# Row-pair sums in two buffers, their wide add on VectorE, and split x in two planes

**Profiler page.** One profiled execution on the slowest core, in us unless ns is written; L12 is line 12 of the kernel. 1 busy time (PEld: TensorE's weight loads), 2 busy tenths in 40 slices (PEclk: granted clock), 3 DMA queues, 4 the chain that ended last, 5 costly groups with the idle time before them and its releaser, 6 DMA issues.

```text
span 276.2 us, 5204 instructions
## 1 busy us (share of the span) xinstructions
PE 256.0 (93%) x1200; PEld 211.8 (77%) x1200; DVE 234.7 (85%) x386; ACT 183.2 (66%) x332; POOL 162.0 (59%) x472
## 2 busy tenths in 40 slices
PE   1729999999999999999999999999999999999955
PEld 1527788988888888888888888888887888888633
DVE  4997889999999989899999999998887787786861
ACT  6615778777777787787776778766555466556434
POOL 0853991949495857717654446660057777877720
PEclk9956999999999999999999999999999999999988
DMA  6804333333333334333333113300000010110104
GB/s 182 297 0 149 117 119 115 114 116 115 114 114 124 141 144 143 131 116 115 116 114 112 57 61 111 114 1 0 1 2 0 1 38 0 40 38 0 39 2 152
DMA packets 7041, 23.95 MB, mean 87 GB/s; under 512 B 1136, under 2 KB 1648, under 8 KB 7024
## 3 DMA queue, kind: packets, MB, share of 16 engines
q1 hardware_dynamic: 7024, 23.76, 25.1%
HBM read 21.66 MB, written 2.10 MB: 86 GB/s over the span
## 4 chain that ended last, share of the span: by engine, by line
PE 83%; DVE 6%; POOL 5%; POOLq 2%; issue 2%; DMA 1%; ACT 0%; SPq 0%; DVEq 0%
PE D L339 9%; PE D L340 9%; PE D L341 9%; PE G L339 9%; PE U L340 9%; PE G L340 9%; PE U L339 9%; PE G L341 9%; PE U L341 9%; POOL w_raw L1029 3%; POOL acc L1033 2%; POOLq L1020 1%; DMA acc<-xT 1%; PE OB L341 1%; PE OB L339 1%
## 5 line engine op out<-in xcount | busy, mean ns | idle before, releaser
L555 ACT ACTIVATE g<-G 128x512 f32<-128x512 f32 x110 | 65.9, 599 | 68.1 <-PE G L341 51.8
L804 DVE TENSOR_TENSOR g<-g,U 128x512 f32<-128x512 f32 x110 | 75.4, 686 | 27.4 <-PE U L341 22.8
L979 POOL CAST xg<-x_hl 128x64 fp32r x256 | 73.7, 340 | 32.7 <-issue 32.7
L789 DVE TENSOR_TENSOR a_lo<-g,a_hi 128x512 fp32r<-128x512 f32 x110 | 79.3, 721 | 0.2
L540 ACT ACTIVATE a_hi<-g 128x512 fp32r<-128x512 f32 x110 | 68.7, 624 | 10.2 <-DVE g L804 10.2
L1029 POOL TENSOR_TENSOR w_raw<-y 128x32 f32 x128 | 36.8, 325 | 28.6 <-DVE y L818 17.2
L784 DVE TENSOR_TENSOR w_lo<-w_raw,w_hi 128x512 fp32r<-128x512 f32 x62 | 44.0, 709 | 0.0
L535 ACT ACTIVATE w_hi<-w_raw 128x512 fp32r<-128x512 f32 x69 | 43.0, 623 | 0.0
L339 PE MATMUL D<-a_hi,w_hi 128*128 128x512 f32 (+1 forms) x92 | 33.4, 364 | 0.0
L340 PE MATMUL D<-a_lo,w_hi 128*128 128x512 f32 (+1 forms) x92 | 32.9, 358 | 0.0
L341 PE MATMUL D<-a_hi,w_lo 128*128 128x512 f32 (+1 forms) x92 | 32.8, 357 | 0.0
(11 more groups left out here) (191 smaller groups left out, 486.7 us busy)
## 6 DMA issues: line engine op xcount, KB each, us to landing
w_raw<-skill_w SPq DMA_DIRECT2D x23, 768.0 KB, 4.3
acc<-xT SPq DMA_DIRECT2D x8, 256.0 KB, 5.7
out_dram<-w_raw SPq DMA_DIRECT2D x8, 256.0 KB, 2.0
w_raw<-shared_w SPq DMA_DIRECT2D x3, 256.0 KB, 4.4
cond_er<-condT SPq DMA_DIRECT2D x16, 4.0 KB
const_sb<-const SPq DMA_DIRECT2D x1, 216.0 KB, 4.9
const_sb<-const SPq DMA_DIRECT2D x1, 195.5 KB, 2.5
lora_raw<-lora_w SPq DMA_DIRECT2D x1, 192.0 KB, 6.4
```

Source lines behind the costliest of these rows:

```text
L555: act.activation(g[(ring + j) % NB][:], G[j % 2][:], ACT.Gelu_apprx_tanh).then_inc(gelu_done, 1)
L789: dve.tensor_tensor(a_lo[a][:], g[a][:], a_hi[a][:].bitcast(f32), ALU.subtract).then_inc(alo_done, 1)
L804: dve.tensor_tensor(g[a][:], g[a][:], U[j % 2][:], ALU.mult).then_inc(mul_done, 1)
L979: last = pool.tensor_copy(x[:, :, i * S:(i + 1) * S], flat[:, ds(row[i], 2 * S)].rearrange("p (k s) -> p k s", s=S))
```

**Old kernel.**

| | before |
|---|---|
| time, median of 3 runs | 277.56 us (276.89 to 277.97) |
| profiled execution, its span | 276.2 us |
| PE busy (x1200 matmuls) | 256.0 us, 93% |
| DVE busy | 234.7 us, 85% |
| ACT busy | 183.2 us, 66% |
| POOL busy | 162.0 us, 59% |

**Reference program.**

```python
def _L0_cond_ref(x, router_logits, skill_gate, skill_up, skill_down, shared_gate, shared_up, shared_down):
    rw = softmax(router_logits)
    w, sel = top_k(rw, 2)                       # 2 of 8 experts for each of 128 batch rows
    w = w / w.sum(axis=-1, keepdims=True)
    ...
    # out[b] = sum over the two chosen experts e: w[b, e] * mlp(x[b], gate[e], up[e], down[e])
    out = out + _gemma_mlp(x, shared_gate, shared_up, shared_down)
    return out

def _gemma_mlp(x, gate_w, up_w, down_w):        # 128 -> 512 -> 128
    return (gelu(x @ gate_w) * (x @ up_w)) @ down_w

def _L1_cond_ref(x, w, W_base, b_base, As, Bs):
    out = x @ W_base.T + b_base
    h = einsum('btc,erc->bter', x, As)
    return out + 2.0 * einsum('bter,eor,be->bto', h, Bs, w)

x = x + _L0_cond_ref(x, cond_8, ...)            # x is (128, 32, 128) float32
x = x + _L1_cond_ref(x, cond_8, ...)
```

**Patch.** The sums of pairs go into two buffers in turn, `pair[0]` and `pair[1]`, and the second buffer takes the place of one of five output buffers. GpSimd sums the rows of the eight tiles one after the other, in the order of the second layer, in code written out for each tile in place of two loops; from the third tile on it waits until the tile two before has been added. The wide add of 512 columns is VectorE's, as `add_pairs`: in the first step of units 26 to 30 for tiles 2 to 6, after the second step of unit 30 for tile 0, and after that unit for tiles 1 and 7. `x_hl` has all high parts in one plane and all low parts in another, where before the two parts of a row stood side by side; the splits, the gather and the shared units' matmuls read and write it so.

```diff
@@ -109,7 +109,7 @@
 
 
         acc = sb("acc", [P, B * S])
-        x_hl = sb("x_hl", [P, B, 2, S], f32r)
+        x_hl = sb("x_hl", [P, 2, B * S], f32r)
         y = sb("y", [P, SLOTS * S])
         w_raw = [sb(f"w_raw{i}", [P, WC]) for i in range(2)]
         w_hi = [sb(f"w_hi{i}", [P, WC], f32r) for i in range(2)]
@@ -132,7 +132,8 @@
         h_lo = sb("h_lo", [P, N], f32r)
 
 
-        pair, *out_sb = (w[:, i * N:(i + 1) * N] for w in w_raw for i in range(3))
+        *pair, out_0, out_1, out_2, out_3 = (w[:, i * N:(i + 1) * N] for w in w_raw for i in range(3))
+        out_sb = (out_0, out_1, out_2, out_3)
         OUTS = len(out_sb)
 
         const_sb = sb("const_sb", [P, C_END])
@@ -379,7 +380,7 @@
                     rhs = (x[:, 0, :], x[:, 1, :])
                     pe.wait_ge(half_gathered if this == "h" else full_gathered, number(v, this))
                 else:
-                    rhs = tuple(x_hl[:, ds(t * T, T), k, :] for k in range(2))
+                    rhs = tuple(x_hl[:, k, ds(t * N, N)] for k in range(2))
                 for j in range(steps_of(this)):
                     q = first_step(v, this) + j
                     first = isinstance(v, int) and q < 2
@@ -511,8 +512,7 @@
             def split_x(t):
 
                 act.wait_ge(x0_in if t == 0 else x_in[t - 1], 16)
-                act.activation(x_hl[:, t * T:(t + 1) * T, 0, :],
-                               acc[:, t * N:(t + 1) * N].rearrange("p (b s) -> p b s", s=S), ACT.Copy
+                act.activation(x_hl[:, 0, t * N:(t + 1) * N], acc[:, t * N:(t + 1) * N], ACT.Copy
                                ).then_inc(x_hi_done, 1)
 
 
@@ -569,7 +569,7 @@
             def split_z(n, t, out, reused=False):
 
                 if isinstance(t, int) and t < FIRST:
-                    act.wait_ge(pairs_added, LAST + t)
+                    act.wait_ge(pairs_added, LORA_ORDER.index(t) + 1)
                 else:
                     act.wait_ge(y_done, t + UNITS + 1)
                 if reused:
@@ -602,7 +602,7 @@
             def tables():
 
                 act.wait_ge(tables_done, 1)
-                act.activation(slot_i[:], HB[0:1, 0:SLOTS], ACT.Copy, scale=float(2 * S))
+                act.activation(slot_i[:], HB[0:1, 0:SLOTS], ACT.Copy, scale=float(S))
                 act.activation(pos_i[:].rearrange("p b k -> p k b"),
                                D[1][0:1, 0:K * B].rearrange("p (k b) -> p k b", k=K), ACT.Copy,
                                scale=float(S)).then_inc(tables_ready, 1)
@@ -700,9 +700,9 @@
             def split_x(t, done):
 
                 dve.wait_ge(x_hi_done, t + 1)
-                dve.tensor_tensor(x_hl[:, t * T:(t + 1) * T, 1, :],
-                                  acc[:, t * N:(t + 1) * N].rearrange("p (b s) -> p b s", s=S),
-                                  x_hl[:, t * T:(t + 1) * T, 0, :].bitcast(f32), ALU.subtract).then_inc(done, 1)
+                c = slice(t * N, (t + 1) * N)
+                dve.tensor_tensor(x_hl[:, 1, c], acc[:, c], x_hl[:, 0, c].bitcast(f32), ALU.subtract
+                                  ).then_inc(done, 1)
 
             split_x(0, x0_lo_done)
 
@@ -824,8 +824,14 @@
 
                 dve.wait_ge(down_done, v + 1)
                 if not (isinstance(v, int) and v < FIRST):
-                    dve.wait_ge(pairs_added, TILES if t == TILES - 1 else t - FIRST + 1)
+                    dve.wait_ge(pairs_added, LORA_ORDER.index(t) + 1)
                 dve.tensor_tensor(acc[:, cols(t)], D[par][:], acc[:, cols(t)], ALU.add).then_inc(y_done, 1)
+
+            def add_pairs(t):
+
+                n = LORA_ORDER.index(t)
+                dve.wait_ge(pair_done, n + 1)
+                dve.tensor_tensor(acc[:, cols(t)], acc[:, cols(t)], pair[n % 2], ALU.add).then_inc(pairs_added, 1)
 
             def split_z(n, t, out, z_high):
                 dve.wait_ge(zhi_done, n + 1)
@@ -904,7 +910,7 @@
 
                 n, t = v - 26, v - 24
                 between = [(0, split_h, (n - 1, h_lo[:], h_hi[:], HB))] if n > 0 else []
-                between += [(1, finish_shared, (v - 1, 1 - par, t)),
+                between += [(0, add_pairs, (t,)), (1, finish_shared, (v - 1, 1 - par, t)),
                             (2, split_z, (n, t, z_lo[par][:], z_hi[par][:]))]
                 return dict(between=between, after_step=[(3, weigh_h, (n, t, HB))])
 
@@ -912,12 +918,14 @@
                 unit(v, v % 2, caught_up=0, **lora_steps(v, v % 2))
                 catch_up(v)
             last = lora_steps(30, 0)
-            last["after_step"] = [(2, split_z, (5, 0, TAIL[5][0][1], TAIL[5][0][0]))]
+            last["after_step"] = [(1, add_pairs, (0,)), (2, split_z, (5, 0, TAIL[5][0][1], TAIL[5][0][0]))]
             unit(30, 0, caught_up=0, **last)
             catch_up(30)
 
+            add_pairs(1)
             weigh_h(4, 6, HB)
             split_z(6, 1, TAIL[6][0][1], TAIL[6][0][0])
+            add_pairs(7)
             finish_shared(30, 0, 7)
             split_h(4, h_lo[:], h_hi[:], HB)
             weigh_h(5, 0, TAIL[5][1][0])
@@ -953,9 +961,8 @@
 
             for t in range(1, TILES - 1):
                 pool.wait_ge(x_hi_done, t + 1)
-                pool.tensor_tensor(x_hl[:, t * T:(t + 1) * T, 1, :],
-                                   acc[:, t * N:(t + 1) * N].rearrange("p (b s) -> p b s", s=S),
-                                   x_hl[:, t * T:(t + 1) * T, 0, :].bitcast(f32), ALU.subtract
+                c = slice(t * N, (t + 1) * N)
+                pool.tensor_tensor(x_hl[:, 1, c], acc[:, c], x_hl[:, 0, c].bitcast(f32), ALU.subtract
                                    ).then_inc(x_lo_done, 1)
 
             pool.wait_ge(tables_ready, 1)
@@ -971,13 +978,11 @@
                     pool.wait_ge(up_done, first_step(after, its) + steps_of(its))
                 _, row = nc.values_load_multi_w_load_instructions(
                     slot_i[0:1, ds(first_slot(v, kind), rows(kind))], engines=[ENG.Pool],
-                    min_val=0, max_val=(B - 1) * 2 * S,
-                    skip_runtime_bounds_check_because="the slots hold 64 times a batch row's number")
-                flat = x_hl[:].rearrange("p b k s -> p (b k s)")
+                    min_val=0, max_val=(B - 1) * S,
+                    skip_runtime_bounds_check_because="the slots hold 32 times a batch row's number")
                 x = xg_half if kind == "h" else xg[buf]
                 for i in range(rows(kind)):
-                    last = pool.tensor_copy(x[:, :, i * S:(i + 1) * S],
-                                            flat[:, ds(row[i], 2 * S)].rearrange("p (k s) -> p k s", s=S))
+                    last = pool.tensor_copy(x[:, :, i * S:(i + 1) * S], x_hl[:, :, ds(row[i], S)])
                 last.then_inc(half_gathered if kind == "h" else full_gathered, 1)
 
             def split_down(v):
@@ -1013,7 +1018,7 @@
                 gather(v + 1, "f", 0, after=v - 1, its="f")
             gather(24, "f", 1, after=22, its="f")
 
-            def combine(t, before):
+            def add_rows(t, n):
 
                 flat = pos_i[:].rearrange("p b k -> p (b k)")
                 for h in range(2):
@@ -1021,24 +1026,18 @@
                         flat[0:1, ds(t * K * T + h * T, T)], engines=[ENG.Pool],
                         min_val=0, max_val=(SLOTS - 1) * S,
                         skip_runtime_bounds_check_because="the positions are 32 times a slot's number")
-                    if h == 0:
-
+                    if h == 0 and n == 0:
                         pool.wait_ge(y_done, FIRST + UNITS)
+                    if h == 0 and n >= 2:
+                        pool.wait_ge(pairs_added, n - 1)
                     for i in range(T // 2):
                         c = (h * T // 2 + i) * S
-                        last = pool.tensor_tensor(pair[:, c:c + S], y[:, ds(at[2 * i], S)],
+                        last = pool.tensor_tensor(pair[n % 2][:, c:c + S], y[:, ds(at[2 * i], S)],
                                                   y[:, ds(at[2 * i + 1], S)], ALU.add)
                 last.then_inc(pair_done, 1)
-                pool.wait_ge(pair_done, before + 1)
-                pool.tensor_tensor(acc[:, cols(t)], acc[:, cols(t)], pair, ALU.add
-                                   ).then_inc(pairs_added, 1)
-                pool.wait_ge(pairs_added, before + 1)
-
-            with pool.Fori(FIRST, TILES - 1) as t:
-                combine(t, t - FIRST)
-            with pool.Fori(0, FIRST) as t:
-                combine(t, t + LAST - 1)
-            combine(TILES - 1, TILES - 1)
+
+            for n, t in enumerate(LORA_ORDER):
+                add_rows(t, n)
 
 
 _OUT = "out_dram"
```

**Outcome.** Change in run time: -1.1%.

| | before | after |
|---|---|---|
| time, median of 4 runs each | 277.32 us (276.89 to 277.97) | 274.19 us (272.71 to 276.27) |
| ratio, 95% interval | | 0.9891 [0.9858, 0.9924] |
| profiled execution, span | 276.2 us | 273.3 us |
| last `finish_shared` starts at | 264.40 | 260.51 |
| from there to the end of the span | 11.8 us | 12.8 us |

What follows compares the result with a forecast made beforehand. TensorE was taken to bound most of the span, GpSimd the end; 2.2 us from an earlier last `finish_shared` plus half of 1.8 us of clock gain made 3.1 us, from 277.56 to 274.5 us, range 272.3 to 276.7 us.

Steps and rivals of the forecast that it cites:

- What ends the new chain: Kernel's end: VectorE's add in unit 30's first step, ending about 251.2, releases tiles 1 and 7; last `finish_shared` 262.2, not 264.40.
- the forecast 10.3: GpSimd's last stretch after the release: tile 1's sums 4.4 us, 1.4 us between tiles, tile 7's sums 4.5 us.
- VectorE's adds cost TensorE nothing in the units: Units before the end: VectorE's adds fit into its idle time, 0.83 us before 251.37 in the last unit; no TensorE cost.
- What the wide add's move is worth: GpSimd's chain: 1.3 to 1.5 us off each tile, but GpSimd doesn't run ahead by eight times that.
- the sum: Whole kernel: 2.2 us from the earlier `finish_shared` plus half of 1.8 us, 3.1 us, from 277.56 to 274.5 us.
- The layout of x does nothing: `x_hl`: the new layout moves the same elements and should do nothing.
- The clock: TensorE's tail after tile 7: less idling, some nine matmuls at 2.4 not 1.2 GHz, up to 1.8 us, about an even chance.

**Why the forecast time came out, and where its steps missed.**

**The main cause.** The end of the kernel before hung on GpSimd's chain of eight tiles: sums, wide add, idle time, and again. The change ended that chain 4.6 us earlier (259.68 for 264.29), 1.4 us of it by an earlier start, since it took wide adds and idle time off GpSimd. Of the two, the idle time was enough. It was a wait in the wrong place: GpSimd waited for its own wide add, and only then went round its loop and loaded the first 16 register values of the next tile, 1.05 us, with the engine standing for 1.4 to 1.6 us in each tile. Putting the wide add back on GpSimd, and leaving the rest of the change, made the kernel still faster: 269.44 us, a ratio of 0.9722 to the kernel before, where the whole change has 0.9891. So moving the wide add gave back more than half of what the rest gains. One pair buffer did as well (269.71 us). Moving one wait ahead of the register loads again, in that kernel, cost 3.1 us (272.84 us) and lengthened the chain from 50.7 to 58.6 us; with the loops it was some 2 us longer still (60.8 us before). The other part of the 4.5 us between that kernel and the one before is an earlier start of the chain (1.5 us) and a tail at a higher clock (1.6 us). All these kernels have the planes; what the planes give in them, no run shows apart. The Trainium skill, "Perfetto Trace Analysis", section "Sequencer Loop", says that a sequencer queues an engine instruction and carries out a control instruction itself. The trace agrees: where the wait stood behind the load, the load began at 238.0 and the wide add ran beside it from 238.08 on; where the wait stood ahead, the load began at 238.3, after the wide add's end at 238.23.

**Where the gain went.** The change took 11.1 us of wide adds and 12.8 us of idle time off GpSimd's chain, and put in 17.4 us of waiting for VectorE's `add_pairs`, since each of the two buffers comes free only in a later unit, which TensorE paces; the sums became 3.2 us longer. The chain went from 60.8 to 57.6 us, about a seventh of the 23.9 us taken off. A third buffer, which loosens that wait, gave 271.49 us (ratio 0.9779). Of the idle time taken off, what counts behind the last wait is the gap between the last two tiles, 1.4 us; the gaps saved ahead of it went into waiting.

**What ends the new chain was forecast rightly.** The prediction had the sums of tiles 1 and 7 released by VectorE's add in the first step of the last unit, and the last `finish_shared` at 262.2. The run with the pair sums alone, without the planes, had it at 262.47. In the kernel after, the add ended at 248.53, GpSimd's wait for it at 248.72, and the sums at 259.68. The forecast had the add end at 251.2: with the pair sums alone it ended at 250.59, and in the kernel after TensorE reached the last unit another 2.1 us earlier, from an earlier start and shorter shared units. That the stretch of 10.96 us was near the forecast 10.3 is partly luck: the gap of 1.4 us between the two tiles vanished, and the sums took 5.5 us a tile for the 4.4 and 4.5 assumed.

**VectorE's adds cost TensorE nothing in the units: right.** VectorE still waited 0.15 us for TensorE behind the add in the first step of unit 30, TensorE was busy for 57.95 of the 58 us before 258, and a shared unit took 10.32 us, as it did with the wide add back on GpSimd.

**What the wide add's move is worth: missed.** The prediction took the 1.3 to 1.5 us of the wide add as what GpSimd is spared in each tile, and 1.4 us between tiles as fixed. It was the other way round: the gap could go, and the add could stay. That touched the sum little, since it didn't multiply the sparing by eight, but read the end from the release.

**The layout of x does nothing: missed.** The matmuls that read `x_hl` start 0.227 us apart from one plane, 0.237 from rows with their two parts side by side, and a shared unit takes 10.32 us for 10.53 (236.33 to 246.65, and 238.72 to 249.25). Alone this made the kernel slower, 278.26 for 277.03 us, ratio 1.0038 [1.0021, 1.0056]: while GpSimd sets the end, TensorE just idles longer (4.90 us for 3.31) and then ran at the 1.2 GHz level between 266 and 270 us, so the tail took 12.85 us for 11.8. Why the loss in the median is as large as 1.2 us is shown only in part. With the sums it helps up to the last `finish_shared`, since their release is paced by the units: 260.51 with both, 262.47 with the sums alone. The ratio of the sums alone is 0.9948 [0.9931, 0.9965], of both 0.9891 [0.9858, 0.9924]; but of the four runs of both, the two with the lower mean clock (275.12 and 276.27 us) were no faster than the sums alone (275.66 us).

**The clock: an even chance was given, and it was one.** The prediction gave an even chance to 1.8 us from a TensorE that idles less, and counted half of it. The idle time before tile 7's first product fell only from 3.31 to 3.05 us, and in the profiled execution the clock fell at 262.0, still within it; the matmuls behind it ran 0.43 us apart, at 1.2 GHz, from 263.65 to 268.3; the tail took 1.0 us longer than before. Of the four timed runs, two had a mean clock of 0.973 (275.12 and 276.27 us) and two of 0.987 (272.71 and 273.26 us).

**Why the sum came out.** In the profiled executions the last `finish_shared` came 3.9 us earlier (260.51 for 264.40) for a forecast 2.2, and the longer tail took 1.0 us back. Of the 3.9 us, 1.4 lay already at the start of the chain, where the last routed result came at 202.09, and in the kernel before at 203.52:

```profile
203.52 5.23 POOL L1029 TENSOR_TENSOR w_raw<-y 128x32 f32 x16 [17.16 <-DVE y L818]
```

That is mostly the clock near the start, which rose at about 23 us for 25: the kernel with three buffers and the same planes, in which it rose at 25 again, had its first sum at 203.29. In the sum's own terms: the release came 2.7 us earlier than forecast, the sums and VectorE's add behind it took 1.0 us longer, and the tail, from which 0.9 us were to be gained, lost 1.0 us. These errors offset each other, and the measured median of 274.19 us lies between the two pairs of runs, at 272.7 to 273.3 and at 275.1 to 276.3 us. So the mechanism of the end was right, and that the number was so near is partly luck.

**What to carry to other kernels.**

Ahead of moving work from an engine that ends a chain, look at what fills its gaps: "issue" between two instructions can be register loads held up by a wait for the engine's own last result. Put that wait behind the loads, and the gap runs under the work; here no work had to move to another engine for it. A hand-over between engines through two buffers ties the producer to the pace of the consumer's queue, here 17.4 us of waits; and a part of a change that speeds an engine off the path can gain nothing alone, or cost time, and pay only with the part that moves the path.

**What the runs showed of the hardware.**

- TensorE's granted clock fell at different points of nearly equal idle times. In the kernel after it fell at 262.0, 2.0 us into 3.05 us of idling, and `finish_shared` to the end took 12.8 us. In the kernel before it was still 1.00 when TensorE began again after 3.31 us, and fell some 0.5 us later, at 267.5. In the kernel with the wide add on GpSimd and the wait ahead of the register loads it stayed at 1.00 through 2.89 us, and the same stretch took 10.2 us.
- Matmuls with a moving operand of 512 columns in runs of 32 elements, 64 apart, start 0.237 us apart, with a contiguous one 0.227 us, at the full clock.
- A VectorE operation that overlaps a wide add of GpSimd took up to 1.1 us longer here. The same operation in unit 30, in the kernel before, where the wide add ran from 255.19 to 256.70, and in the kernel after, where none ran:

```profile
255.47 1.78 DVE L832 TENSOR_TENSOR z_lo<-acc,z_hi 128x512 fp32r<-128x512 f32 x1
```

```profile
252.71 0.73 DVE L838 TENSOR_TENSOR z_lo<-acc,z_hi 128x512 fp32r<-128x512 f32 x1
```

The Trainium skill, "SBUF — State Buffer", section "SBUF: two separate sides", says that an operation of VectorE with two SBUF inputs and one of GpSimd that reads SBUF lock each other out for a whole instruction. The trace agrees in the main: 1.23 us of overlap, 1.05 us of lengthening.
